# Two-layer cross-attention transformer on one core: tokens turned by a transposing DMA, fp16 query products, and VectorE making the low parts

## Chip, core and metric

One of the eight cores of a Trainium2 chip runs one program. The metric is device time in microseconds (us), the median of several runs. TensorE (PE) multiplies, VectorE (DVE) reduces and combines, ScalarE (ACT) applies functions, GpSimd (POOL) does elementwise work on SBUF, and SyncE (SP) issues most DMAs. Each engine works through its own queue in order and waits on semaphores.

## What is computed

x is 8 sequences of 512 tokens by 256 features; the context has the same shape. Two layers follow one another (mask all ones in the data given, biases of the projections left out here):

```python
x = x + attention0(layernorm(x), ctx_1024, mask)   # 16 heads of 16; softmax(q k / 4) v, then w_O
x = x + ffn0(layernorm(x))                         # 256 -> 1024, relu, 4 of 16 blocks kept by a router, -> 256
x = x + attention1(layernorm(x), ctx_1024)
x = x + ffn1(layernorm(x))                         # 256 -> 1024, exact gelu, -> 256
```

## The kernel before

A run is one sequence in one layer, so there are 16 runs (r = 0 to 7 in layer 0, 8 to 15 in layer 1). The program is a list of steps t, each of eight slots s, and every engine walks the same list: a step handles one group of four heads of one run, so four steps make a run and 64 steps the attention. In each slot TensorE makes two score products with the keys on the partitions (`key_scores`, L577, exponentials by ScalarE, L790) and two with the queries on the partitions (`query_scores`, L562, row maxima by VectorE, L926), and in every second slot the product with the values (`times_v`, L591). Score banks of PSUM come from a ring of seven, of five while layer 0's feed-forward runs or the attention has ended. A table written by the planner (`turn_tables`) gives each product its bank and whom it has to wait for.

Beside this, at fixed places of a run's four steps, stand the projections: q and k (`project`, L619, f32, two products of 512 columns each, k of 128), values (`project_v`, L630) and outputs (`project_o`, L642). ScalarE copies q and k out (`projected`, L816), GpSimd splits them into an f16 high and low part (`parts`, L1212 and L1214), and SP writes these to an image in DRAM and reads them back as the stack from which the scores are made.

The feed-forward product of layer 0 runs one to three runs behind the attention, from step 12 to 44: eight chunks of 128 hidden columns a run, at slots 0, 4, 8, 12, 18, 22, 26 and 30 of the run's 32. A chunk is `first_product` (L677, six f16 products of 512 columns: high by high, high by low, low by high, in two halves of the contraction), a relu by ScalarE (`hidden`, L845), a cast to f16 and a subtraction by GpSimd (`hidden_halves`, L1236 and L1238), and the second product (`second_product`, L695). Layer 1's feed-forward comes behind the attention as a tail of eight steps (`TAIL` = 66), one run each; there ScalarE makes the high part (L853) and VectorE the low part (`hidden_low`, L971).

Ahead of each attention and each feed-forward run stands a layer norm: statistics by VectorE (`statistics`, `averages`, L954 and L961), then `normalise` on GpSimd in one go (L1178 to L1191). TensorE turns the normalised tokens, features onto the partitions: `turn` (L606), two halves of four f32 transposes of 128x128. ScalarE copies a half out: `turned_x` (L802) to f32 `xnT` for the query, `turned_xf` (L808) to `xraw` for the feed-forward, which GpSimd then splits (`token_halves`, L1227 and L1229) into `xnTf`. `add_bias` (L1201) adds a bias to the residual on GpSimd. The scales of the f16 weights are found by VectorE for each layer (`weight_maxima`, `part_maxima`, `whole_maxima`, `all_scales`) and applied by GpSimd (`weight_halves`).

Of the kernel before, what the change touches and what calls it, by code (L numbers as in the profile page):

```python
# [34 lines left out]
def merged(nc, ins, out, B, S, D, FF):  # L35
# [115 lines left out]

    def scales_at(t):

        return W_AT.index(t - 5) if t - 5 in W_AT else None
# [8 lines left out]
    def slot_turns(t, s):  # L163
# [11 lines left out]
        r = at_step(t, TURN)  # L175
        if r is not None and s in (0, 4):
            yield ("x", r, s // 4), "act", 0
        if project_at(t, s) is not None:
            yield ("p", *project_at(t, s)), "act", 1
        r = ffn_at(t, F_TURN, -1)  # L180
        if r is not None and s in (3, 5):
            yield ("y", r, s // 4), "act", 0
# [64 lines left out]
    XTURN = [KF["x" if kind == "a" else "y", r, 1] for _, (kind, r) in XSEQ]  # L247

    with ExitStack() as ctx:
# [26 lines left out]
        xnT = sb("xnT", [P, KT, S], F32)  # L276
# [26 lines left out]
        xraw = sb("xraw", [P, KT, 2 * P], F32)  # L303
# [4 lines left out]
        xnTf = sb("xnTf", [P, 2, 2, KT, S], F16)  # L308
        hT = sb("hT", [P, 3, 2, S], F16)
        piece_max = sb("piece_max", [P, 2, 4], F32)  # L310
        part_max = sb("part_max", [P, 2, 4], F32)
        whole_max = sb("whole_max", [4, 1], F32)
        largest = sb("largest", [P, 2, 4], F32)
        power = sb("power", [P, 2, 4], F32)
        inverse = sb("inverse", [P, 2, 4], F32)
        up = sb("up", [P, 2, 4], F32)
        down = sb("down", [P, 2, 4], F32)
# [14 lines left out]
        onesf = probs[:, 2, 1, 0:P]  # L332

# [18 lines left out]
        whi, wlo, xfhi, xflo = sem("whi"), sem("wlo"), sem("xfhi"), sem("xflo")  # L352
        hhi, hlo = sem("hhi"), sem("hlo")
        piece, part, scaled, upd = sem("piece"), sem("part"), sem("scaled"), sem("upd")
        SCALED = (9, 16)
# [18 lines left out]
        def _(sp):  # L374
# [11 lines left out]
            def load_wq(l):  # L386
                if l > 0:
                    sp.wait_ge(kfilled, KF["p", B - 1, 1, 0] + 1)
                sp.dma_start(wq[:, :, :], ins["wq"][l].rearrange("(k p) c -> p k c", p=P)).then_inc(wq_in, 16)
# [95 lines left out]
            for t in range(T_FIRST + 1, T_LAST + 1):  # L485
                r = at_step(t, LOAD)
                if r is not None and 0 < r < B:
                    load_x(r)

# [22 lines left out]
                if g is not None and g % 2 == 1:  # L512
                    sums_in(g // 2)
                if t in W_AT:
                    load_w(W_AT.index(t))
                r = at_step(t, PROJ - 1)
                if r is not None and r > 0:
                    load_c(r)
                if t == TB * B + PROJ - 2:
                    load_wq(1)  # L520
# [16 lines left out]
        def _(pe):  # L537
# [62 lines left out]
            def turn(key, kind, r, half_):  # L600

                pe.wait_ge(xnd, TB * XI[kind, r] + 2 * half_ + 2)
                bank = bank_of((key, r, half_))
# [6 lines left out]
            def project(r, m, kind):  # L610
                if m == 0 and kind == 0:
                    pe.wait_ge(wq_in, 16 * (layer_of(r) + 1))
                    pe.wait_ge(kdrained, KD["x", r, 1] + 1)
# [3 lines left out]
                bank = bank_of(("p", r, m, kind))  # L617
                for k in range(KT):
# [27 lines left out]
            def logits(r):  # L646
                pe.wait_ge(wlo, 1)
                pe.wait_ge(xflo, 2 * (r + 1))
                bank = bank_of(("l", r))
                for m, (a, b, k) in enumerate((a, b, k) for a, b in ((0, 0), (0, 1), (1, 0)) for k in range(KT)):  # L650
                    last = pe.matmul(bank[0:NB, :], rw[:, a, k, :], xnTf[:, r % 2, b, k, :], start=(m == 0), stop=(m == 5))
# [16 lines left out]
            def first_product(r, c):  # L668
                if c == 0:
                    pe.wait_ge(xflo, 2 * (r + 1))  # L670
# [5 lines left out]
                for m, (a, b, k) in enumerate((a, b, k) for a, b in ((0, 0), (0, 1), (1, 0)) for k in range(KT)):  # L676
                    last = pe.matmul(bank, w1[:, a, k, c * P:(c + 1) * P], xnTf[:, r % 2, b, k, :],  # L677
# [23 lines left out]
            def largest_turned(l):  # L701
                pe.wait_ge(part, 3 * (l + 1))
                bank = bank_of(("w", l))
                pe.transpose(bank[0:4, 0:P], part_max[:, l, :], ident_sb[:, :]).then_inc(qfilled, 1)

            def largest_spread(l):
                emptied(("w", l))
                bank = bank_of(("u", l))
                pe.matmul(bank[:, 0:4], whole_max[:, :].to_broadcast([4, P]), ident_sb[0:4, 0:4],
                          start=True, stop=True).then_inc(qfilled, 1)  # L710

            def step(t, masked):
                for s in range(8):
# [13 lines left out]
                    r = at_step(t, TURN)  # L727
                    if r is not None and s in (0, 4):
                        turn("x", "a", r, s // 4)
                    if project_at(t, s) is not None:  # L730
                        project(*project_at(t, s))
                    r = ffn_at(t, F_TURN, -1)
                    if r is not None and s in (3, 5):
                        turn("y", "f", r, s // 4)
# [50 lines left out]
        def _(act):  # L785
# [12 lines left out]
            def turned_x(r, half_):  # L798
                act.wait_ge(kfilled, KF["x", r, half_] + 1)
                if r > 0:  # L800
                    act.wait_ge(kfilled, KF["p", r - 1, 1, 0] + 1)
                act.copy(xnT[:, :, 2 * half_ * P:(2 * half_ + 2) * P].rearrange("p k (t c) -> p t k c", t=2),  # L802
                         ps[:, BANK["x", r, half_], :].rearrange("p (t k c) -> p t k c", t=2, k=KT)).then_inc(kdrained, 1)

            def turned_xf(r, half_):
                act.wait_ge(kfilled, KF["y", r, half_] + 1)
                need(act, xflo, 2 * r + half_, 2 * r + half_)
                act.activation(xraw[:, :, :].rearrange("p k (t c) -> p t k c", t=2),  # L808
                               ps[:, BANK["y", r, half_], :].rearrange("p (t k c) -> p t k c", t=2, k=KT), ACT.Copy,
                               scale=X_SCALE).then_inc(kdrained, 1)  # L810

            def projected(r, m, kind):
# [3 lines left out]
                act.activation(q32[:, :], ps[:, BANK["p", r, m, kind], :], ACT.Identity,  # L816
# [509 lines left out]
```

## Time and profile before

| | before |
|---|---|
| median of 3 runs | 1337.32 us (1337.20 to 1337.42) |
| profiled execution | 1337.85 us |
| its span | 1336.0 us |
| mean granted clock of TensorE | 0.991 of full |
| TensorE matmul busy | 1239.1 us, 93% |
| VectorE, ScalarE, GpSimd busy | 852.5, 806.5, 610.2 us |
| DMA moved | 111.63 MB, mean 84 GB/s |

The span runs from the first to the last instruction of the profiled execution, which takes about 2 us more than that. A page of the profile gives busy times, a chain of waits and groups of instructions; the timeline gives single instructions with their start and length, and in brackets the idle time of the engine just before and what ended it. Matmuls are pipelined, so the time of one is read from its start to the start of the next.

### The profile page before, as it was taken

To read this page: it belongs to the slowest core of one execution; us is meant where nothing else is said; L and a number is where in the kernel's file an instruction comes from. 1 tells how busy PE (TensorE), PEld (TensorE's weight loads), DVE (VectorE), ACT (ScalarE), POOL (GpSimd) and SP (SyncE) were. 2 spreads that over 40 slices of the span, in tenths; PEclk is the share of its full clock that TensorE was granted. 3 is DMA by queue.
4 is the path that set the end of the run, shared out by engine and by line. 5 is a ranking of instruction groups with operands and counts; after the bars stand their busy time and mean duration, and the time that the engine had idled before them with its cause. 6 is when DMAs were issued, how large, how long until landed. Compare 5 with 4: busy or idle time off the path is not lost. (4 is left out here: it accounts for less than half of the span.)

```text
span 1336.0 us, 22415 instructions
## 1 busy us (share of the span) xinstructions
PE 1239.1 (93%) x7620; PEld 501.6 (38%) x7676; DVE 852.5 (64%) x1643; ACT 806.5 (60%) x1491; POOL 610.2 (46%) x741
## 2 busy tenths in 40 slices
PE   4799999999999999999999999989999998999998
PEld 1222324333343333433334333332232332467665
DVE  3898876576565655656656565678787788344343
ACT  1277675555555556555555655667677678865664
POOL 7335863644536455354443543336452210554450
PEclk9799999999999999999999999999999999999999
DMA  6543444332323314233141332424344351110000
GB/s 172 142 111 102 118 131 123 87 82 70 100 48 84 85 59 102 61 84 81 60 104 39 84 77 61 116 66 116 90 122 113 90 116 57 42 33 33 17 33 32
DMA packets 103284, 111.63 MB, mean 84 GB/s; under 512 B 19456, under 2 KB 81664, under 8 KB 103168
## 3 DMA queue, kind: packets, MB, share of 16 engines
q1 hardware_dynamic: 90272, 92.32, 27.3%
q10 hardware_dynamic: 12896, 17.84, 4.1%
q8 instruction: 64, 1.05, 0.3%
q14 instruction: 52, 0.43, 0.1%
HBM read 63.21 MB, written 46.66 MB: 82 GB/s over the span
## 5 line engine op out<-in xcount | busy, mean ns | idle before, releaser
L926 DVE TENSOR_REDUCE nmax<-ps 128x1 bf16<-128x512 f32 x1024 | 652.7, 686 | 348.1 <-PE ps L562 346.1
L790 ACT ACTIVATE probs<-ps 128x512 f32<-128x512 f32 x1024 | 551.5, 596 | 407.2 <-PE ps L577 406.6
L591 PE MATMUL ps_o<-probs,v_sb 128*32 128x512 f32 x2048 | 273.3, 604 | 9.8 <-ACT oraw L822 6.0
L562 PE MATMUL ps<-stack 48*128 48x512 f16 x1024 | 217.2, 384 | 13.9 <-DMA stack<-img 8.4
L695 PE MATMUL ps<-w,hT 128*128 128x256 f16 x1536 | 209.1, 274 | 8.2 <-DVE x_sb L979 4.8
L577 PE MATMUL ps<-stack 49*128 49x512 f16 x1024 | 203.7, 386 | 13.4 <-ACT probs L790 4.4
L677 PE MATMUL ps<-xnTf,w 128*128 128x512 f16 x768 | 187.1, 380 | 4.4 <-ACT probs L790 3.4
L577 PEld LDWEIGHTS ps<-stack 49*128 49x128 f16 x1024 | 49.8, 93 | 328.4 <-issue 154.8
L695 PEld LDWEIGHTS ps<-w,hT 128*128 128x128 f16 x1536 | 136.2, 98 | 94.3 <-issue 58.4
L1236 POOL CAST hT<-h 128x512 f16<-128x512 f32 x64 | 39.0, 610 | 181.4 <-ACT h L845 181.4
L971 DVE SCALAR_TENSOR_TENSOR hT<-h,up,hT 128x512 f16<-128x512 f32 x64 | 53.7, 839 | 105.6 <-ACT hT L853 105.5
L1212 POOL CAST qhl<-q 128x512 f16<-128x512 f32 x64 | 39.2, 612 | 149.9 <-ACT q L816 146.5
L677 PEld LDWEIGHTS ps<-xnTf,w 128*128 128x128 f16 x768 | 69.8, 98 | 89.1 <-issue 17.9
L848 ACT ACTIVATE h<-ps,b,down 128x512 f32<-128x512 f32 x64 | 49.7, 777 | 64.2 <-PE ps L677 64.2
L1178 POOL TENSOR_SCALAR rstd<-mv 128x4 f32<-128x4 f32 x32 | 7.7, 241 | 170.4 <-DVE mv L961 170.1
L1221 POOL TENSOR_TENSOR oT<-num,rbc 128x512 f32<-128x512 f32 x32 | 40.6, 1269 | 95.4 <-DMA num<-oscr 90.1
L562 PEld LDWEIGHTS ps<-stack 48*128 48x128 f16 x1024 | 57.5, 95 | 54.5 <-DVE nmax L926 15.5
L1214 POOL TENSOR_TENSOR qhl<-q,qhl 128x512 f16<-128x512 f32 x64 | 74.1, 1158 | 5.2
L1238 POOL TENSOR_TENSOR hT<-h,hT 128x512 f16<-128x512 f32 x64 | 74.0, 1156 | 5.2
L1191 POOL TENSOR_SCALAR xn<-x_sb,rstd 128x256 f32<-128x256 f32 x128 | 73.5, 586 | 5.5 <-issue 5.2
L619 PE MATMUL ps<-cT,wk 128*128 128x512 f32 x128 | 65.1, 632 | 9.3 <-DMA cT<-in_ctx 9.3
L630 PE MATMUL ps<-wv,cT 128*128 128x256 f32 x256 | 66.5, 404 | 3.9 <-DVE nmax L926 3.9
(107 smaller groups left out, 1131.9 us busy)
## 6 DMA issues: line engine op xcount, KB each, us to landing
img<-qhl SPq DMA_DIRECT2D x192, 128.0 KB
stack<-img SPq DMA_DIRECT2D x62, 384.0 KB, 5.9
oscr<-oraw ACTq DMA_DIRECT2D x64, 256.0 KB, 4.0
rbc<-rscr SPq DMA_DIRECT2D x32, 256.0 KB
num<-oscr SPq DMA_DIRECT2D x32, 256.0 KB
cT<-in_ctx SPq DMA_DIRECT2D x15, 512.0 KB, 3.7
x_sb<-in_x SPq DMA_DIRECT2D x8, 512.0 KB, 4.7
out<-x_sb SPq DMA_DIRECT2D x8, 512.0 KB, 2.9
```

Of the source, the lines that this page charges most:

```text
L562: last = pe.matmul(out_ap, stack[rows, q, qt * P:(qt + 1) * P], stack[rows, k, :], start=True, stop=not masked)
L577: last = pe.matmul(out_ap, stack[rows, k, kt * P:(kt + 1) * P], stack[rows, q, :], start=True, stop=not masked)
L591: last = pe.matmul(ps_o[32 * j:32 * (j + 1), :], v_sb[:, r % 2, kt * H + (g % TB) * G + j, :], probs[:, n % 3, j, :], start=(kt == 0), sto ...
L619: last = pe.matmul(bank, (wq, wk)[kind][:, k, m * P:(m + 1) * P], xnT[:, k, :] if kind == 0 else cT[:, k, :], start=(k == 0), stop=(k == K ...
L630: last = pe.matmul(bank[:, tt * D:(tt + 1) * D], cT[:, k, at], wv[:, k, :], start=(k == 0), stop=(k == KT - 1))
L677: last = pe.matmul(bank, w1[:, a, k, c * P:(c + 1) * P], xnTf[:, r % 2, b, k, :], start=(m == 0), stop=(r >= B and m == 5))
L695: last = pe.matmul(ps_t[:, y_bank(r) + tt // 2, tt % 2, :], hT[:, n % 3, a, tt * P:(tt + 1) * P], w2[:, b, c, :], start=(c == 0 and m == 0 ...
L790: act.activation(probs[:, e % 3, j, :], ps[:, BANK["e", g, kt, j], :], ACT.Exp, scale=1.0 / DH**0.5).then_inc(kdrained, 1)
L926: dve.tensor_reduce(nmax[:, g % 2, c:c + 1], ps[:, BANK["s", g, qt, pair, a], :], AX_X, ALU.max).then_inc(qdrained, 1)
L1191: pool.tensor_scalar(xn[:, tt, :], x_sb[:, rows_of(r) + tt, :], rstd[:, 2, tt:tt + 1], rstd[:, 1, tt:tt + 1], ALU.add, ALU.mult).then_inc( ...
L1214: pool.tensor_tensor(qhl[:, kind, 1, :], q32[:, :], qhl[:, kind, 0, :], ALU.subtract).then_inc(qlo, 1)
L1238: pool.tensor_tensor(hT[:, n % 3, 1, :], h32[:, n % 2, :], hT[:, n % 3, 0, :], ALU.subtract).then_inc(hlo, 1)
```

## The change

- The 31 turns behind the first one leave TensorE. `normalise` now scales by 2048, and two further stages on GpSimd cast the tokens to f16 (`xh`, high) and subtract (low); one DMA on SP's queue turns all of it (128 partitions x 2048 f16) into `xaT` or `xfT`. The two copies of ScalarE per turn and `token_halves` go.
- `normalise` is issued in four stages, in slots 4, 6, 7 of the step and 0 of the next (attention), in 6, 7, 0, 2 (layer-0 feed-forward) or in 0 to 3 (tail). The layer-0 feed-forward statistics come earlier.
- The query product of runs 1 to 15 is six f16 products in place of two f32 ones. The query weights get a scale of their own (a third set of scales, the first found in step -1) and are split by GpSimd at steps 1 and 28; `load_wq(1)` moves to step 2.
- Moving operands from `xaT` and `xfT` are read as four pieces of 128 columns.
- The low part of a hidden chunk of layer 0 is made by VectorE too (one subtraction), no longer by GpSimd.

```diff
+    def stage_at(t, s):
+        r = at_step(t, STATS)
+        if r is not None and s in (4, 6, 7):
+            return "a", r, (4, 6, 7).index(s)
+        r = at_step(t, STATS + 1)
+        if r is not None and s == 0:
+            return "a", r, 3
+        r = at_step(t, F_STATS)
+        if r is not None and r < B and s in (6, 7):
+            return "f", r, s - 6
+        r = at_step(t, F_STATS + 1)
+        if r is not None and r < B and s in (0, 2):
+            return "f", r, 2 + s // 2
+        r = ffn_at(t, F_TURN, -1)
+        if r is not None and r >= B and s < 4:
+            return "f", r, s
+        return None
...
+            def turn(kind, r):
+                i = XI[kind, r]
+                sp.wait_ge(xhlo, i)
+                if kind == "a" and r > 1:
+                    sp.wait_ge(kfilled, KF["p", r - 1, 1, 0] + 1)
+                if kind == "f" and r > 1:
+                    sp.wait_ge(kfilled, KF["h", r - 2, NC - 1] + 1)
+                dst = xaT[:, :, :, :, :] if kind == "a" else xfT[:, r % 2]
+                sp.dma_start(dst.rearrange("p t h k c -> p (t h k) c"), xh[:, :, :, :].rearrange("p t h d -> p (t h d)"),
+                             transpose=True).then_inc(xtd, 16)
...
+                r = at_step(t, TURN)
+                if r is not None and r > 0:
+                    turn("a", r)
+                r = ffn_at(t, F_TURN, -1)
+                if r is not None and r >= B:
+                    turn("f", r)
...
                     sums_in(g // 2)
+                r = ffn_at(t, F_TURN, -1)
+                if r is not None and r < B:
+                    turn("f", r)
...
+                if kind == 0 and r > 0:
+                    for i, (a, b, k) in enumerate((a, b, k) for a, b in ((0, 0), (0, 1), (1, 0)) for k in range(KT)):
+                        last = pe.matmul(bank.rearrange("p (t c) -> p t c", t=TB), wqh[:, a, k, m * P:(m + 1) * P],
+                                         xaT[:, :, b, k, :], start=(i == 0), stop=(i == 5))
...
-                    last = pe.matmul(bank, w1[:, a, k, c * P:(c + 1) * P], xnTf[:, r % 2, b, k, :],
+                    last = pe.matmul(bank.rearrange("p (t c) -> p t c", t=TB), w1[:, a, k, c * P:(c + 1) * P], xfT[:, r % 2, :, b, k, :],
...
             def hidden_low(r, c):
                 n = NC * r + c
                 dve.wait_ge(hhi, n + 1)
-                dve.scalar_tensor_tensor(hT[:, n % 3, 1, :], h32[:, n % 2, :], up[:, 1, 3:4], hT[:, n % 3, 0, :],
+                if r < B:
+                    dve.tensor_tensor(hT[:, n % 3, 1, :], h32[:, n % 2, :], hT[:, n % 3, 0, :], ALU.subtract).then_inc(hlo, 1)
+                    return
+                dve.scalar_tensor_tensor(hT[:, n % 3, 1, :], h32[:, n % 2, :], up[:, 2, 3:4], hT[:, n % 3, 0, :],
...
-                    if 8 * t + s - 1 in F_AT and F_AT[8 * t + s - 1][0] >= B:
+                    if 8 * t + s - 1 in F_AT:
                         hidden_low(*F_AT[8 * t + s - 1])
...
+                if stage == 2 and i > 0:
+                    pool.wait_ge(xnd, TB * (i + 1))
+                    need(pool, xtd, 16 * (i - 1), i - 1)
+                    pool.tensor_copy(xh[:, :, 0, :], xn[:, :, :]).then_inc(xhhi, 1)
+                if stage == 3 and i > 0:
+                    pool.wait_ge(xhhi, i)
+                    pool.tensor_tensor(xh[:, :, 1, :], xn[:, :, :], xh[:, :, 0, :], ALU.subtract).then_inc(xhlo, 1)
...
-            def hidden_halves(r, c):
+            def hidden_high(r, c):
                 n = NC * r + c
                 pool.wait_ge(kdrained, KD["h", r, c] + 1)
                 need(pool, yp, n - 2, n - 2)
                 pool.tensor_copy(hT[:, n % 3, 0, :], h32[:, n % 2, :]).then_inc(hhi, 1)
-                pool.wait_ge(hhi, n + 1)
-                pool.tensor_tensor(hT[:, n % 3, 1, :], h32[:, n % 2, :], hT[:, n % 3, 0, :],
-                                   ALU.subtract).then_inc(hlo, 1)
```

## Rows read from the trace of the kernel before

**Rows 1.** The page, part 1: busy us, share of the span, instructions.
```profile
PE 1239.1 (93%) x7620; PEld 501.6 (38%) x7676; DVE 852.5 (64%) x1643; ACT 806.5 (60%) x1491; POOL 610.2 (46%) x741
```

**Rows 2.** The page, part 4: the chain that ended last, by line.
```profile
PE ps L695 7%; PE ps L677 7%; PE ps_o L591 6%; PE ps L577 4%; PE ps L619 3%; PE ps L562 3%; PE ps L642 2%; ACT probs L790 2%; PE ps L630 2%; DVE nmax L926 1%; PE ps L606 1%; DVE x_sb L942 0%; ACTq L828 0%; ACT q L816 0%; PE ps L598 0%
```

**Rows 3.** Busy time by stretch: us, PE, PEld, DVE, ACT, POOL, PEclk, DMA share, GB/s.
```profile
710.00:785.00 75.00, 71.71 (x440) 27.00 (x446) 42.83 (x88) 43.00 (x83) 38.04 (x45) 1.00 0.30 77
952.40:1008.30 55.90, 52.27 (x320) 16.39 (x316) 44.49 (x79) 39.58 (x79) 30.09 (x42) 1.00 0.42 106
1200.00:1336.00 136.00, 130.31 (x909) 90.38 (x906) 54.95 (x95) 75.22 (x103) 50.46 (x55) 0.99 0.08 28
```

**Rows 4.** Timeline of PE, layer 0 with feed-forward: start us, us, engine, line, tiles.
```profile
800.26 0.66 PE L606 MATMUL ps<-ident_sb,xn 128*128 128x128 f32 x4
...
800.80 1.47 PE L677 MATMUL ps<-xnTf,w 128*128 128x512 f16 x6
...
820.56 1.98 PE L619 MATMUL ps<-xnT,wq 128*128 128x512 f32 x4
...
822.47 0.39 PE L577 MATMUL ps<-stack 49*128 49x512 f16 x2
```

**Rows 5.** Timeline of PE, layer 1 without feed-forward.
```profile
987.42 0.63 PE L606 MATMUL ps<-ident_sb,xn 128*128 128x128 f32 x4 [0.53 <-DVE x_sb L942]
```

**Rows 6.** Timeline of PE in the tail.
```profile
1159.49 1.46 PE L677 MATMUL ps<-xnTf,w 128*128 128x512 f16 x6
1160.78 1.47 PE L695 MATMUL ps<-w,hT 128*128 128x256 f16 x12
1162.09 1.46 PE L677 MATMUL ps<-xnTf,w 128*128 128x512 f16 x6
```

**Rows 7.** Timeline of PE, layer 0: a wait for a low part.
```profile
798.29 0.50 PE L695 MATMUL ps<-w,hT 128*128 128x256 f16 x3 [0.41 <-POOL hT L1238]
```

**Rows 8.** Timeline of POOL and DVE at the start of the tail.
```profile
1155.73 3.21 POOL L1191 TENSOR_SCALAR xn<-x_sb,rstd 128x256 f32<-128x256 f32 x4 [0.17 <-issue]
1155.81 0.75 DVE L971 SCALAR_TENSOR_TENSOR hT<-h,up,hT 128x512 f16<-128x512 f32 x1 [7.40 <-ACT hT L853]
...
1162.37 1.16 POOL L1229 TENSOR_TENSOR xnTf<-xraw,xnTf 128x512 f16<-128x512 f32 x1
1162.55 1.52 DVE L971 SCALAR_TENSOR_TENSOR hT<-h,up,hT 128x512 f16<-128x512 f32 x1 [0.73 <-ACT hT L853]
```

**Rows 9.** Timeline of POOL and DVE around the third chunk of a layer-0 run.
```profile
721.62 0.61 POOL L1236 CAST hT<-h 128x512 f16<-128x512 f32 x1 [6.42 <-ACT h L845]
...
722.76 1.29 DVE L926 TENSOR_REDUCE nmax<-ps 128x1 bf16<-128x512 f32 x2 [1.19 <-PE ps L562]
...
723.42 2.35 POOL L1201 TENSOR_TENSOR x_sb<-x_sb,bo_b 128x1024 f32<-128x1024 f32 x1
```

**Rows 10.** DMA issues: tiles, queue, count, KB each, median us to landing.
```profile
stack<-img SPq DMA_DIRECT2D x62, 384.0 KB, 5.9
...
cT<-in_ctx SPq DMA_DIRECT2D x15, 512.0 KB, 3.7
...
rscr<-rec SPq DMA_DIRECT2D x32, 16.0 KB, 1.4
```

**Rows 11.** Timelines of SP, PE and POOL: when turned tokens could leave and are needed.
```profile
749.60 0.62 SPq L455 DMA_DIRECT2D den<-oscr  x1
...
760.94 1.46 PE L651 MATMUL ps<-xnTf,rw 128*16 128x512 f16 x6
...
1039.84 2.16 POOL L1191 TENSOR_SCALAR xn<-x_sb,rstd 128x256 f32<-128x256 f32 x4 [0.18 <-issue]
...
1057.80 1.96 PE L619 MATMUL ps<-xnT,wq 128*128 128x512 f32 x4 [0.53 <-ACT probs L790]
```

**Rows 12.** Timeline of POOL and PE at the start of the tail.
```profile
1144.17 2.17 POOL L1191 TENSOR_SCALAR xn<-x_sb,rstd 128x256 f32<-128x256 f32 x4 [0.17 <-issue]
...
1152.74 2.76 PE L677 MATMUL ps<-xnTf,w 128*128 128x512 f16 x12 [1.01 <-POOL xnTf L1229]
```

More of the change, by code:

```diff
@@ L815, in projected @@
                 need(act, qlo, u, u)
[L816 to L817 removed]
+                bias = bqk[:, layer_of(r), 2 * m + kind:2 * m + kind + 1]
+                if kind == 0 and r > 0:
+                    if m == 0 and r % B <= 1:
+                        act.wait_ge(scaled, SCALED[layer_of(r)])
+                    act.activation(q32[:, :], ps[:, BANK["p", r, m, kind], :], ACT.Identity, bias=bias,
+                                   scale=down[:, layer_of(r), 4:5]).then_inc(kdrained, 1)
+                else:
+                    act.activation(q32[:, :], ps[:, BANK["p", r, m, kind], :], ACT.Identity, bias=bias).then_inc(kdrained, 1)
             def take_o(g):
@@ L1106, in _ @@
                     r = ffn_at(t, F_STATS, -2)
-                    if r is not None and s >= TB:
+                    if r is not None and r < B and s in (1, 2, 4, 5):
+                        statistics("f", r, (1, 2, 4, 5).index(s))
+                    if r is not None and r < B and s == 6:
+                        averages("f", r)
+                    if r is not None and r >= B and s >= TB:
                         statistics("f", r, s - TB)
                     r = ffn_at(t, F_TURN, -1)
-                    if r is not None and s == 0:
+                    if r is not None and r >= B and s == 0:
                         averages("f", r)
@@ new lines, in normalise @@
+            def normalise(kind, r, stage):
+                i = XI[kind, r]
+                if stage == 0:
+                    pool.wait_ge(mvd, TB * (i + 1))
+                    pool.tensor_scalar(rstd[:, 0, :], mv[:, :, 1], EPS, X_SCALE**-2, ALU.add, ALU.mult).then_inc(var1, 1)
+                    need(pool, xnd, TB * i, i)
+                    pool.tensor_scalar(rstd[:, 2, :], mv[:, :, 0], -1.0, None, ALU.mult).then_inc(negd, 1)
+                    pool.wait_ge(var1, i + 1)
+                    pool.tensor_tensor(rstd[:, 1, :], rstd[:, 0, :], half[:, :], ALU.pow).then_inc(rsd, 1)
+                if stage == (1 if i > 0 else 0):
+                    pool.wait_ge(negd, i + 1)
+                    pool.wait_ge(rsd, i + 1)
+                    if i == 1:
+                        pool.wait_ge(kfilled, KF["x", 0, 1] + 1)
+                    if i > 0:
+                        need(pool, xhlo, i - 1, i - 1)
+                        before_kind, before_r = XSEQ[i - 1][1]
+                        if before_kind == "f" and before_r < B:
+                            pool.wait_ge(qfilled, QF["t", before_r] + 1)
+                    for tt in range(TB):
+                        pool.tensor_scalar(xn[:, tt, :], x_sb[:, rows_of(r) + tt, :], rstd[:, 2, tt:tt + 1], rstd[:, 1, tt:tt + 1],
+                                           ALU.add, ALU.mult).then_inc(xnd, 1)
+                if stage == 2 and i > 0:
[5 more added lines that the diff above has]
+                    pool.tensor_tensor(xh[:, :, 1, :], xn[:, :, :], xh[:, :, 0, :], ALU.subtract).then_inc(xhlo, 1)
@@ L1249, in _ @@
                         parts(*project_at(u // 8, u % 8))
-                    r = at_step(t, STATS)
-                    if r is not None and s == TB:
-                        normalise("a", r)
+                    if stage_at(t, s) is not None:
+                        normalise(*stage_at(t, s))
                     if t == TURN and s == 0:
@@ L1272, in _ @@
                         divide(g // 2)
+                    if t == 1 and s == 0:
+                        query_weights(0)
+                    if t == TB * B + PROJ - 2 and s == 0:
+                        query_weights(1)
                     if t == W_AT[0] + 6 and s == 0:
```

256 lines of the change are left out of this document (119 added, 137 removed).

## Prediction

> **What bounds the kernel now.** I read the page's busy times first: TensorE's matmuls fill 93% of the span [rows 1]. The chain of waits ends in TensorE lines almost alone [rows 2], and stalls of the other engines hardly appear in it. So work taken from TensorE shortens the run, unless another engine is close behind. The table by stage says where that holds [rows 3]. In a layer-0 stretch with the feed-forward product running beside the attention, TensorE is busy 71.7 of 75 us and VectorE 42.8: wide room. In a layer-1 stretch without it, TensorE has 52.3 of 55.9 us and VectorE 44.5: there VectorE is close. In the tail TensorE is alone with its second bound far off.
>
> **TensorE's turns.** 15 of 16 attention turns and all 16 feed-forward turns leave TensorE, 31 turns of two halves. One half (four 128x128 transposes) holds TensorE from 800.26 until the next group starts at 800.80, 0.54 us; I take 0.5 [rows 4]. By place: 15 turns lie in the layer-0 stretch with feed-forward (8 attention, 7 feed-forward): 15 x 2 x 0.5 = 15.0 us. 8 lie in the tail; the first of them meets a TensorE that waits anyway, 7 count: 7.0 us. The other 8 (7 attention, 1 feed-forward) lie in stretches without feed-forward. There a turn starts after 0.53 us of waiting for VectorE, which has four maxima and an output addition to catch up with [rows 5]: VectorE sets the pace, so the gain is between 0 and 0.5 us a half. I take 0.15, near the lower end because of that row: 2.4 us.
>
> **The query product.** Two f32 products a call (four instructions) hold TensorE from 820.56 to 822.47, 1.91 us [rows 4]. Six f16 products of 512 columns take 1.29 us in the tail (1159.49 to 1160.78) [rows 6]. 30 calls x 0.6 = 18.0 us. In both kinds of stretch VectorE and ScalarE idle during this product, so this gain is whole.
>
> **The moving operand in four pieces** of 128 columns is new, for the first product, the router and the query: 768 + 48 + 180 instructions. No row has it. Twelve instructions of 256 columns take 1.30 us, the columns of six of 512 [rows 6], so shorter runs cost nothing: I take 0. The far end is the f32 transpose, 128 columns in 0.13 us [rows 4]: four of these in place of 0.22 us would be 0.3 us x 996, some 300 us. I keep it only among the cases outside the range; nothing here points to it.
>
> **GpSimd's order.** A normalisation now issues in four stages, with feed-forward casts between them. Before, the whole of it stood ahead of one cast a run, and TensorE waited 0.41 us for that chunk's low part [rows 7]. 8 runs: 3.3 us back. Of GpSimd's own work, 64 subtractions and the halves of the turned tokens go; two operations on 128x1024 per turn and three for each layer's query weights come. The sum is about even, in an engine idle half the time.
>
> **VectorE's low parts.** 64 subtractions with two SBUF inputs go onto VectorE's queue in layer 0, each behind that slot's maxima and waiting for GpSimd's cast; the next slot's maxima stand behind it, and TensorE waits for those to get its banks back. The nearest row for one is the tail's, 0.75 us [rows 8]. The cover: VectorE idles 1.19 us before the next maxima, and the cast ends at 722.23 while those start at 722.76 [rows 9]. A low part that ends at 723.0 is 0.2 us late, inside that slack. This goes for seven chunks of eight, which GpSimd leaves alone or follows with short work. Behind the third chunk of a run GpSimd goes straight on to the 2.35 us bias addition [rows 9]. If that takes the SBUF access first, the low part starts at 724.6, ends near 725.2, and the maxima are 2.5 us late: 2.5 - 1.2 of slack = 1.3 us of TensorE, 8 x 1.3 = 10.4 us. The bounds are 0 and that. The tail has both cases: a VectorE instruction of two SBUF inputs that starts 0.08 us behind a GpSimd one runs its normal 0.75 us, and one that starts 0.18 us behind takes 1.52 us, until the other has ended and 0.5 more [rows 8]. Here GpSimd issues without a wait and VectorE through a semaphore, so I expect some 0.13 us between them and, between two ends, take the blocked case, since the row that was blocked is a two-input GpSimd instruction as well.
>
> The Trainium skill (SBUF — State Buffer, Who interferes with whom) says that whichever of two such instructions issues first keeps the shared pair for its whole length. By that the cost is the 10.4 us; by the row with 0.08 us it would be 0.
>
> **The transposing DMA.** 31 transfers of 512 KB, SBUF to SBUF. No row shows one. The nearest are 512 KB from HBM, 3.7 us to landing, and 384 KB in 1 KB pieces, 5.9 us [rows 10]. I take 6 us. It costs nothing while it lands in time. On SP's queue the layer-0 feed-forward turn stands behind the read of the sums, issued at 749.60 and done by 750.2; the router product that needs it starts at 760.94: 10.7 us of room [rows 11]. The attention turn without feed-forward: scaling done at 1042.0, cast and subtraction on 128x1024 (twice 0.61 [rows 9] and twice 1.16 [rows 8]) until 1045.5, query product at 1057.8: 12.3 us [rows 11]. In the tail a step is eight slots of 2.6 us [rows 6], 20.8. Of these GpSimd needs at most 3.2 for the scaling [rows 8], 3.5 for the two halves, 2.4 for the bias addition [rows 9] and under 2 for the small statistics: 10 us remain. What SP holds behind its wait (sums, images) is due later than these.
>
> At the start of the tail nothing covers it: scaling ends at 1146.3, + 3.5 = 1149.9, + 6 = 1156, against the first product at 1152.74 now [rows 12]: 3.3 us lost.
>
> The layer-0 query scale on VectorE before the first step, the weight halves at step 1 and ScalarE's 31 x 2 fewer copies touch nothing on the path: at the head TensorE and VectorE wait for images, and ScalarE idles. I cost them at 0.
>
> **Sum.** 15.0 + 7.0 + 2.4 + 18.0 + 3.3 = 45.7 gained, 10.4 + 3.3 = 13.7 lost: 32.0 net. The profiled execution took 1337.85 us (span 1336.0); less 32.0 that is 1305.8. The median of the three runs lies 0.5 below it, so 1305 us.
>
> **Rivals.**
> (a) VectorE gets the access first each time, no stall behind the bias addition: 10.4 less, 1295 us. For it: the 0.08 us row. Against: the 0.18 us row. Chance 0.20.
> (b) Slower: the transposing DMA works block after block. It decides where products wait for the turned tokens. A small transfer of 16 KB lands in 1.4 us [rows 10]; 16 blocks of 128x128 at that would be 22 us. Then the layer-0 feed-forward turns stall TensorE 11.3 us x 8, the attention turns without feed-forward 9.7 x 7, seven tail steps 12 each, the tail's start 16 more: some 258 us, about 1563. The gain is used up where 8(L-10.7) + 7(L-12.3) + 7(L-10) + (L-6) reaches 32, at a landing of L = 12.2 us. Against it: every 400 to 500 KB transfer here lands in half that. Chance 0.13.
> The Trainium skill (VectorE: DVE Perf Modes, The three transpose paths) gives 1309 ns for one 128x128 block through the DMA; sixteen in a row would by this estimate be 21 us, this rival. Its page Advanced Engine Details and Errata (X-Bar Transpose (TRN2)) calls such DMAs as fast as regular ones, the 6 us above. No run yet shows either.
> (c) VectorE's wait for GpSimd stalls TensorE at all 64 chunks, for its whole 0.75 us each: 48.0 in place of 10.4, 1343 us. For it: TensorE's scores have few banks to run ahead in. Against: the 1.19 us of slack. Chance 0.07.
> (d) The query product does not get cheaper, because six weight loads come out in the open: 18 less gained, 1323 us. Against: the first product's loads are hidden. Chance 0.04.
>
> **Numbers.** The forecast itself, 1300 to 1318, has 0.56; its ends are the 0 to 0.5 us of the turns beside VectorE (+5.6 and -2.4) and half the blocked stalls. 0.2%, 2.7 us, is about what a measurement of this kernel can tell. Faster: 0.56 + 0.20 + 0.04 = 0.80. Same: 0.04, the parts of (b) and (c) near their break-even. Slower: the rest of (b) and (c), 0.16. The range runs from below (a), 1290, to 1345, above (c); it leaves out most of (b), what is beyond (a) and the far end of the moving operand, some 0.18.
>
> **What would show it.** Right: no transposes on TensorE behind the first run, L619's query line replaced by six f16 products in 1.3 to 1.4 us, a layer-0 run of 75 us shortened by 3 less the stall, VectorE's low parts 0.7 us but near 3 us once a run, the transposing DMA landing in under 10 us. Wrong: idle TensorE ahead of the router or query products (b), first-product matmuls over 0.25 us apart, or VectorE as the releaser of TensorE in most layer-0 slots (c).

## The result, and the profile after

The median fell from 1337.37 us (1337.20 to 1339.22) to 1329.27 us (1326.30 to 1329.56): 8.1 us, a ratio of 0.9927 [0.9911, 0.9943]. The forecast was 1305 us, 32 us faster. The sign held and the time lies in the range given; the size does not. The profiled execution took 1329.13 us, its span is 1327.4 us, 8.6 less than before. Mean granted clock 0.981 (0.991 before); VectorE busy 927.1 us, GpSimd 592.2, 127.83 MB moved.

What was bought is there. First the page's busy times, to be held against [rows 1]:

```profile
PE 1217.8 (92%) x7442; PEld 479.3 (36%) x7491; DVE 927.1 (70%) x1715; ACT 778.4 (59%) x1429; POOL 592.2 (45%) x681
```

TensorE's timeline in layer 0, the query product and what follows it, against the 1.91 us of [rows 4]:

```profile
593.29 1.47 PE L666 MATMUL ps<-xaT,wqh 128*128 128x512 f16 x6
594.70 0.39 PE L619 MATMUL ps<-stack 49*128 49x512 f16 x2
```

1.41 us: 0.5 saved a call where the forecast has 0.6. The moving operand in four pieces costs nothing: the six instructions of a first product take 1.29 to 1.31 us or 1.60 to 1.62 from start to start in nearly all calls, in both kernels. The transposing DMA, all 31 of them (nanoseconds in the queue; the last row is issue to landing):

```profile
L450 SPq DMA_TRANSPOSE xfT<-xh x16: 1623/1952/2972, 185.4 to 1289.4; - x16
L450 SPq DMA_TRANSPOSE xaT<-xh x15: 1814/1964/4210, 47.4 to 1040.2; - x15
...
DMA to landing us min/median/max: 4.3/4.3/6.2
```

4.3 us for 512 KB, near the plain load's 3.7 of [rows 10]: rival (b) is out. The trace agrees with the Trainium skill (Advanced Engine Details and Errata, X-Bar Transpose (TRN2)), which calls such DMAs as fast as regular ones. It does not bear out the estimate of 21 us that the prediction worked out, 16 blocks in a row at the 1309 ns for one block of the Trainium skill (VectorE: DVE Perf Modes, The three transpose paths).

So the gain must have been lost again, and a ruler shows where. Once a step TensorE turns the maxima with one small product; its 64 start times, numbered from 0, mark the steps of both kernels. Here the two that bound a run of four steps, before and then after:

```profile
699.46 0.22 PE L598 MATMUL ps<-identb,nmax 128*16 128x128 bf16 x1
...
782.50 0.22 PE L598 MATMUL ps<-identb,nmax 128*16 128x128 bf16 x1
```

```profile
699.83 0.22 PE L640 MATMUL ps<-identb,nmax 128*16 128x128 bf16 x1
...
781.52 0.22 PE L640 MATMUL ps<-identb,nmax 128*16 128x128 bf16 x1
```

83.04 us became 81.69. (The 75 us stretch of [rows 3], which the prediction calls a run, is nine tenths of one.) Up to marker 9 the changed kernel is 1.4 us ahead; from 9 to 12 it loses 6.1; from 12 to 44, with the feed-forward product, it wins 4.5, where the forecast's terms make 17.5 (turns 15.0, 16 of the 30 query calls 9.6, GpSimd's order 3.3, less 10.4); from 44 to 63 it wins 7.4; in the tail 1.4 where 3.7 were forecast. Three places are short, and the trace names a wait at each.

**The third chunk.** GpSimd's, VectorE's and TensorE's timelines, in that order:

```profile
557.50 0.61 POOL L1311 CAST hT<-h 128x512 f16<-128x512 f32 x1 [2.89 <-ACT h L891]
558.07 2.35 POOL L1285 TENSOR_TENSOR x_sb<-x_sb,bo_b 128x1024 f32<-128x1024 f32 x1
...
558.14 2.83 DVE L1016 TENSOR_TENSOR hT<-h,hT 128x512 f16<-128x512 f32 x1 [0.95 <-POOL hT L1311]
560.89 0.41 DVE L998 BATCH_NORM_STATS2 stat<-x_sb 128x6 f32<-128x256 f32 x1
561.23 0.33 DVE L1010 RECIPROCAL rec<-den 128x32 f32<-128x32 f32 x1
561.48 1.22 DVE L968 TENSOR_REDUCE nmax<-ps 128x1 bf16<-128x512 f32 x2
...
562.16 0.39 PE L619 MATMUL ps<-stack 49*128 49x512 f16 x1 [1.31 <-DVE nmax L968]
562.75 0.39 PE L604 MATMUL ps<-stack 48*128 48x512 f16 x1 [0.20 <-DVE nmax L968]
```

The low part starts 0.07 us behind the bias addition and takes 2.83 us. Behind it stand a statistic, which this change moved into that slot, and a reciprocal, and only then the maxima. Of the 64 low parts 47 take 0.69 us, these 8 take 2.83, and 9 that start right behind a division of 1.27 us (those of the eighth chunks and one more) take 1.75.

**Step 10**, once. GpSimd, ScalarE, TensorE:

```profile
173.65 1.26 POOL L1305 TENSOR_TENSOR oT<-num,rbc 128x512 f32<-128x512 f32 x1 [2.25 <-DMA num<-oscr]
174.90 0.93 POOL L1223 TENSOR_SCALAR w1raw<-w1raw,up 128x256 f32<-128x256 f32 x1
...
178.64 1.04 POOL L1273 CAST xh<-xn 128x1024 f16<-128x1024 f32 x1
179.64 1.15 POOL L1293 TENSOR_TENSOR q<-q,rowany 128x512 f32<-128x512 f32 x1
...
182.79 0.69 ACT L863 ACTIVATE q<-ps,bqk 128x512 f32<-128x512 f32 x1 [4.66 <-POOL qhl L1298]
...
183.54 0.61 PE L619 MATMUL ps<-stack 49*128 49x512 f16 x2 [4.77 <-ACT q L863]
```

The division waits for its numerators, which SP issued late (behind the transposing DMA that it waited for); weight halves and the cast of the tokens stand between it and the query's parts; ScalarE cannot empty the next projection before these are made; TensorE stands still for 4.77 us.

**The tail's start**: SP, then TensorE, against [rows 12]:

```profile
1142.53 1.82 SPq L450 DMA_TRANSPOSE xfT<-xh  x1
...
1146.87 5.21 PE L729 MATMUL ps<-xfT,w 128*128 128x512 f16 x12 [3.20 <-DMA xfT<-xh]
1152.01 1.06 PE L633 MATMUL ps_o<-probs,v_sb 128*32 128x512 f32 x8
...
1169.55 0.82 PE L729 MATMUL ps<-xfT,w 128*128 128x512 f16 x3 [0.73 <-DMA xfT<-xh]
```

A wait of 3.20 us, then twelve products in 5.21 us that took 2.76 before, and another 0.73 us a run later.

### The profile page after: what moved, and what is told of

Same layout as the page of the kernel before. It is cut to its first block and busy times, and to the rows that moved or that the text cites. A ratio compares the mean times of both kernels' runs of the same rounds, so it can differ in the third digit from the quotient of the medians.

```text
span 1327.4 us, 21945 instructions
## 1 busy us (share of the span) xinstructions
PE 1217.8 (92%) x7442; PEld 479.3 (36%) x7491; DVE 927.1 (70%) x1715; ACT 778.4 (59%) x1429; POOL 592.2 (45%) x681
## 2 busy tenths in 40 slices
DMA packets 167760, 127.83 MB, mean 96 GB/s; under 512 B 83936, under 2 KB 146144, under 8 KB 167648
## 5 line engine op out<-in xcount | busy, mean ns | idle before, releaser
L604 PE MATMUL ps<-stack 48*128 48x512 f16 x1024 | 233.1, 386 | 23.0 <-DVE nmax L968 9.3
L619 PE MATMUL ps<-stack 49*128 49x512 f16 x1024 | 210.7, 388 | 33.1 <-DVE nmax L968 11.5
L729 PE MATMUL ps<-xfT,w 128*128 128x512 f16 x768 | 189.9, 384 | 7.3 <-DMA xfT<-xh 3.9
L1018 DVE SCALAR_TENSOR_TENSOR hT<-h,up,hT 128x512 f16<-128x512 f32 x64 | 64.6, 1010 | 93.3 <-ACT hT L899 93.2
L1016 DVE TENSOR_TENSOR hT<-h,hT 128x512 f16<-128x512 f32 x64 | 70.8, 1107 | 57.0 <-POOL hT L1311 57.0
L729 PEld LDWEIGHTS ps<-xfT,w 128*128 128x128 f16 x768 | 70.3, 99 | 99.9 <-issue 27.6
L604 PEld LDWEIGHTS ps<-stack 48*128 48x128 f16 x1024 | 62.1, 95 | 79.1 <-DVE nmax L968 38.4
L1268 POOL TENSOR_SCALAR xn<-x_sb,rstd 128x256 f32<-128x256 f32 x128 | 77.9, 620 | 4.4 <-issue 4.3
L1276 POOL TENSOR_TENSOR xh<-xn,xh 128x1024 f16<-128x1024 f32 x31 | 68.8, 2218 | 1.3
```

Source lines behind the costliest of these rows:

```text
L604: last = pe.matmul(out_ap, stack[rows, q, qt * P:(qt + 1) * P], stack[rows, k, :], start=True, stop=not masked)
L619: last = pe.matmul(out_ap, stack[rows, k, kt * P:(kt + 1) * P], stack[rows, q, :], start=True, stop=not masked)
L729: last = pe.matmul(bank.rearrange("p (t c) -> p t c", t=TB), w1[:, a, k, c * P:(c + 1) * P], xfT[:, r % 2, :, b, k, :], start=(m == 0), st ...
L1016: dve.tensor_tensor(hT[:, n % 3, 1, :], h32[:, n % 2, :], hT[:, n % 3, 0, :], ALU.subtract).then_inc(hlo, 1)
L1268: pool.tensor_scalar(xn[:, tt, :], x_sb[:, rows_of(r) + tt, :], rstd[:, 2, tt:tt + 1], rstd[:, 1, tt:tt + 1], ALU.add, ALU.mult).then_inc( ...
L1276: pool.tensor_tensor(xh[:, :, 1, :], xn[:, :, :], xh[:, :, 0, :], ALU.subtract).then_inc(xhlo, 1)
```

## The experiments

Each kernel is the changed one with the edit shown, but for one built on the kernel before. Ratios are to the kernel before (changed kernel 0.9927). Gains by stretch are worked out from the start times of the small product, as above, in each profiled execution; stretches repeat to about 1.5 us between executions, the first two (up to 9, and 9 to 12) only to about 4.

**Bias addition earlier.**

```diff
-                    if r is not None and r > 0 and s == TB:
+                    if r is not None and r > 0 and s == 0:
                         add_bias("a", r)
```

> One edit to the changed kernel: GpSimd's bias addition of the attention moves from slot 4 of its step to slot 0, ahead of the third chunk's cast instead of right behind it. Theory (access): in the changed kernel the low part of the third chunk takes 2.8 us instead of 0.69 because the 2.35 us bias addition holds the SBUF access; behind it stand a statistic and a reciprocal, and only then the maxima that TensorE waits for, some 2.2 us of TensorE a run. Then all low parts behind a third chunk fall to about 0.7 us, the eight stalls go, and the time falls by 8 x 2.2 = 17.6 us, from 1329.3 to about 1312. By the price that the forecast put on it, 1.3 us a run, it would be 1319. Rival (load): what costs is that VectorE has a low part and moved statistics in its queue at all, whoever holds the access: then the stall ahead of the key products stays at 1 us or more and the time stays at 1327 to 1330.

Measured: 1310.57 us, ratio 0.9797 [0.9779, 0.9815], 17.4 us less than the changed kernel (1.30% of 1337.4). All 8 low parts of third chunks take 0.69 us. The stretch 12 to 44 gains 21.7 instead of 4.5. Theory confirmed, the forecast's price of 10.4 is not.

**The same order, one wait more.**

```diff
             def add_bias(kind, r):
+                if kind == "a" and B > r - 4 >= 0:
+                    pool.wait_ge(hlo, NC * (r - 4) + 3)
```

> One wait added to the changed kernel, nothing moved: ahead of the bias addition of the attention, where it stands right behind the cast of the third chunk, GpSimd waits until VectorE has made that chunk's low part. Theory (access, decided by who issues first): with VectorE first, the low part takes 0.7 us, GpSimd starts its 2.35 us about 0.8 us later, and an added wait makes the kernel faster by some 17 us, to about 1312. Rival (load of VectorE's queue): the wait changes nothing for VectorE, 1328 to 1331. Rival (the bias addition delays what follows it on GpSimd, whatever VectorE does): slower, by up to 8 x 0.8 us, 1336.

Measured: 1312.29 us, 0.9801 [0.9788, 0.9815]. GpSimd, then VectorE:

```profile
548.85 0.61 POOL L1313 CAST hT<-h 128x512 f16<-128x512 f32 x1 [2.89 <-ACT h L891]
550.27 2.36 POOL L1287 TENSOR_TENSOR x_sb<-x_sb,bo_b 128x1024 f32<-128x1024 f32 x1 [0.81 <-DVE hT L1016]
...
549.50 0.69 DVE L1016 TENSOR_TENSOR hT<-h,hT 128x512 f16<-128x512 f32 x1 [0.95 <-POOL hT L1313]
550.11 0.42 DVE L998 BATCH_NORM_STATS2 stat<-x_sb 128x6 f32<-128x256 f32 x1
```

An added wait of 0.81 us makes the kernel 16.9 us faster: VectorE's place in its queue and its work are as in the changed kernel, and only who goes first differs. This is the page's rule that was weighed in the prediction (the Trainium skill, SBUF — State Buffer, Who interferes with whom); the trace agrees, 0.69 us first and 2.83 second.

**Why 2.2 us a run and not 1.3.** The blocked low part is kept; the statistic and the reciprocal behind it move.

```diff
-                    if r is not None and r < B and s in (1, 2, 4, 5):
-                        statistics("f", r, (1, 2, 4, 5).index(s))
+                    if r is not None and r < B and s in (2, 3, 4, 5):
+                        statistics("f", r, s - 2)
...
-                    if g is not None and g % 2 == 1 and s == 1:
+                    if g is not None and g % 2 == 1 and s == (2 if t % TB == 1 and t in range(*NARROW) else 1):
                         reciprocals(g // 2)
```

> The blocked low part stays as it is in the changed kernel; only what stands between it and the next maxima on VectorE's queue moves: the first feed-forward statistic of a run from slot 1 to slot 2 (the second to slot 3), and the reciprocal of that step from slot 1 to slot 2. It asks which term made the stall 2.2 us a run instead of the forecast's 1.3. Theory (the queue behind the blocked instruction): these two, 0.41 and 0.33 us long with 0.59 us between the starts of the first and of the maxima, are the difference, and the time falls by 8 x 0.6 to 8 x 0.9, 5 to 7 us: ratio to the kernel before 0.988 to 0.989 against 0.9927 for the changed kernel. Rival (the slack of 1.2 us was taken too large, the queue does not matter): within 2 us of the changed kernel, ratio 0.992 or more.

Measured: 1322.65 us, 0.9871 [0.9856, 0.9887], 7.5 us less with some 3 us of uncertainty; by stretches 4.6 (9.1 instead of 4.5 from 12 to 44). VectorE, then TensorE:

```profile
555.79 2.83 DVE L1016 TENSOR_TENSOR hT<-h,hT 128x512 f16<-128x512 f32 x1 [0.95 <-POOL hT L1311]
558.54 1.28 DVE L968 TENSOR_REDUCE nmax<-ps 128x1 bf16<-128x512 f32 x2
...
559.28 0.39 PE L619 MATMUL ps<-stack 49*128 49x512 f16 x1 [0.78 <-DVE nmax L968]
559.88 0.39 PE L604 MATMUL ps<-stack 48*128 48x512 f16 x1 [0.21 <-DVE nmax L968]
```

The maxima come straight behind the low part, and TensorE's wait falls from 1.31 to 0.78 us. The queue behind a blocked instruction is part of its price: 0.6 us a run by the stretches. The rest, 17.2 less 4.6 over eight runs, is 1.6, where the forecast had 1.3. In other words, a blocked low part is 2.1 us longer (2.83 less 0.69): with the queue behind it TensorE loses all of that, without the queue 1.6. So the slack is some 0.5 us at best, where the forecast took 1.2.

**Last weight halves later.**

```diff
-                    if W_AT[0] + 6 <= t < W_AT[0] + 6 + NC // 2 and s in (3, 7):
+                    if W_AT[0] + 6 <= t < W_AT[0] + 6 + NC // 2 and s in (3, 7) and (t, s) != (W_AT[0] + 9, 7):
                         weight_halves(0, 2 * (t - W_AT[0] - 6) + s // 4)
+                    if t == W_AT[0] + 10 and s == 7:
+                        weight_halves(0, NC - 1)
```

> One edit to the changed kernel: the halves of the last pair of feed-forward weights (3.8 us of GpSimd) move from the last slot of step 9 to the last slot of step 10. Theory (queue): the changed kernel loses 7.1 us in step 10, once, because GpSimd reaches the query's parts at 179.6 us instead of 173.5, behind a division that waits for its transfer, these halves and the cast of the tokens, so that ScalarE holds the query back and TensorE stands still for 4.8 us. Without the halves in front the parts come 3.8 us sooner: TensorE's idle falls from 4.8 to 1 us and the total by 4 to 7 us, to 1322 to 1325. Rival (transfers: SP's queue behind the transposing transfer alone makes it late): the idle stays at 3 us or more and the total within 2 us of 1329.

Measured: 1324.52 us, 0.9888 [0.9872, 0.9905], 5.2 us less. The query's parts begin at 173.43 us, as early as before the change, and the 4.77 us are gone; the stretch 9 to 12 goes from -6.1 to +0.1. So the stall was GpSimd's queue. The moved halves are not free either: the router's products of the next step now wait for them, and of the 8.1 us that the edit wins from marker 9 to 10, 1.9 are lost again from 10 to 11.

```profile
183.66 1.24 PE L703 MATMUL ps<-xfT,rw 128*16 128x512 f16 x5 [1.75 <-POOL w L1231]
```

That SP's late issue began it is seen in the trace only; no run took it away.

**First tail normalisation half a step earlier** (in step 64, slots 4 to 7, statistics in its slots 0 to 3).

```diff
+        if t == TAIL - 2 and s >= 4:
+            return "f", B, s - 4
         r = ffn_at(t, F_TURN, -1)
-        if r is not None and r >= B and s < 4:
+        if r is not None and r > B and s < 4:
             return "f", r, s
...
```

> One edit to the changed kernel, at the tail's start: statistics and normalisation of the first tail run are done half a step earlier, ahead of the output addition that VectorE's queue waited 7.3 us for, so that the transposing transfer starts at about 1135 us instead of 1142.5. Theory: the 3.2 us of TensorE's wait for the turned tokens go, and with SP no longer held, the reciprocals go out sooner, the division of the last but one pair comes sooner and the 0.7 us ahead of the second run's first product go too: -3.9 us, to 1325.4. If the slow matmuls behind the wait (12 in 5.2 us instead of 2.8 in the kernel before) come from the wait, another 2.4 us go: 1323. Rival (the tail's start is bounded by the last scores and values, not by the tokens): TensorE then waits for something else at the same place and less than 1 us is won.

Measured: 1322.43 us, 0.9877 [0.9857, 0.9897], 6.7 us less. SP, then TensorE:

```profile
1132.94 1.80 SPq L452 DMA_TRANSPOSE xfT<-xh  x1
...
1143.53 2.76 PE L731 MATMUL ps<-xfT,w 128*128 128x512 f16 x12
1146.22 1.07 PE L635 MATMUL ps_o<-probs,v_sb 128*32 128x512 f32 x8
```

No wait, and the twelve products take 2.76 us again, at a granted clock of 1.00 (1143.4 to 1149.0): their slowness came with the wait. The tail gains 6.6 instead of 1.4; another 1.8 of this profiled execution's gain lies in the stretch 9 to 12, which the edit does not touch.

**The three together, and a fourth**: the division ahead of the eighth chunk's cast.

```diff
-                    if g is not None and g % 2 == 1 and s == 7:
+                    if g is not None and g % 2 == 1 and s == (6 if t % TB == 3 and t in range(*NARROW) else 7):
                         divide(g // 2)
```

> The three edits tried singly, together: bias addition earlier, last weight halves later, first tail normalisation earlier. Theory (three separate losses at three places, none hiding another): the gains add up, against the changed kernel 17.4 + 5.2 + 6.7 = 29.3 us, so about 1300. Rival (they share a cause, the slower clock behind any long wait of TensorE): the sum is smaller by several us, 1305 or more.

> The same three edits and a fourth: in the steps where GpSimd's division stands right behind the cast of a run's eighth chunk, it is issued one slot sooner, ahead of that cast. In the changed kernel the eighth chunk's low part takes 1.75 us instead of 0.69 behind it. Theory (slack): the 1.06 us more lie inside the 1.2 us for which VectorE idles ahead of its next maxima, no statistic stands between, so the low parts fall to 0.7 us and the time stays within 2 us of the kernel with three edits. Rival (any blocked low part reaches TensorE in full): 8 x 1.06 = 8.5 us less than with three edits.

Measured: three edits 1302.64 us, 0.9721 [0.9705, 0.9737]: 27.6 us less than the changed kernel, so the three losses add up. Four edits 1297.94 us, 0.9681 [0.9665, 0.9698]. The fourth is worth some 5 us (3.8 by the stretch 12 to 44), between theory and rival: of the 1.06 us of a blocked eighth low part the slack takes about half, and some 0.5 us a run reach TensorE. In this profiled execution the stretch 9 to 12 still loses 3.2 us: the router's products wait 1.81 us for the moved weight halves, and the granted clock around that wait is 0.80 (179 to 190 us); with the weight halves moved alone it was 1.00 (180 to 190).

**Low parts on GpSimd again.**

```diff
-                    if 8 * t + s - 1 in F_AT:
+                    if 8 * t + s - 1 in F_AT and F_AT[8 * t + s - 1][0] >= B:
                         hidden_low(*F_AT[8 * t + s - 1])
...
                 pool.tensor_copy(hT[:, n % 3, 0, :], h32[:, n % 2, :]).then_inc(hhi, 1)
+                pool.wait_ge(hhi, n + 1)
+                pool.tensor_tensor(hT[:, n % 3, 1, :], h32[:, n % 2, :], hT[:, n % 3, 0, :],
+                                   ALU.subtract).then_inc(hlo, 1)
```

> The changed kernel with one part undone: the low parts of the layer-0 hidden values are made by GpSimd again (64 subtractions of 1.16 us, straight behind their casts), VectorE makes only the tail's. Everything else of the change stays. Theory (access): no VectorE instruction with two SBUF inputs stands behind the casts any more, so the eight stalls of 2.2 us go as they did with the bias addition moved, about 1312, and the other 56 low parts cost nothing on either engine. Rival (VectorE's load): the 0.69 us of each of the 64 low parts count as well, and the time falls below 1305. Rival (GpSimd's load): with 74 us more on GpSimd the casts and query parts come late and the time stays above 1318.

Measured: 1299.37 us, 0.9700 [0.9683, 0.9716], with the waits of step 10 and of the tail still in it. From 12 to 44 it gains 30.9: 9.2 more than with the bias moved. The access theory alone does not give this number: 3.8 of the 9.2 are the eighth chunks, and the other 5.4 are what low parts cost more on VectorE than on GpSimd even when next to none is blocked. Two score products behind the low part of a run's fifth chunk, and two behind the sixth, with four edits (low parts on VectorE):

```profile
488.44 0.74 PE L606 MATMUL ps<-stack 48*128 48x512 f16 x2
...
497.50 0.76 PE L606 MATMUL ps<-stack 48*128 48x512 f16 x2
```

and the same two with the low parts on GpSimd, in the last kernel below:

```profile
483.31 0.38 PE L606 MATMUL ps<-stack 48*128 48x512 f16 x2
...
492.00 0.38 PE L606 MATMUL ps<-stack 48*128 48x512 f16 x2
```

The second product of the pair comes 0.36 us late, too short a wait to be listed as idle. From marker 12 to 44 a pair takes over 0.45 us 23 times out of 254 with four edits, 3 times out of 256 in the last kernel; beyond 0.38 us a pair these add up to 6.8 and 0.8 us, which is about the 5.4. That VectorE is the one they wait for is read from the comparison, not from a row.

**VectorE's low parts alone, on the kernel before.** The edit is the last one the other way round, with the subtraction as in the changed kernel; GpSimd normalises in one go.

> One part of the change alone, on the kernel before: VectorE makes the layer-0 low parts, each behind GpSimd's cast; turns, query product and the order of the rest as before. Theory (access): behind the third chunk of a run the 2.35 us bias addition blocks VectorE here too, but no statistic stands between the low part and the next maxima in this order, so some 1.9 us a run in place of 2.2, 15 us in all; the 0.4 us a run that TensorE waited for GpSimd's low part come back: about 1349 against 1337.4. Forecast's price, 1.3 us a run: 1344. Rival (the loss needs the changed order or the transfers, and does not come from the low parts): 1334 to 1338. Rival (all 64 low parts cost their length): 1370 or more.

Measured: 1388.71 us, 1.0364 [1.0346, 1.0381], 48.8 us slower: only the last expectation holds the number, and its mechanism is not what the trace shows. GpSimd, VectorE, TensorE at a second chunk, and TensorE at the third and the fourth:

```profile
567.23 2.17 POOL L1194 TENSOR_SCALAR xn<-x_sb,rstd 128x256 f32<-128x256 f32 x4 [0.17 <-issue]
569.34 0.61 POOL L1239 CAST hT<-h 128x512 f16<-128x512 f32 x1
...
569.99 0.69 DVE L972 TENSOR_TENSOR hT<-h,hT 128x512 f16<-128x512 f32 x1 [3.41 <-POOL hT L1239]
...
571.34 0.39 PE L577 MATMUL ps<-stack 49*128 49x512 f16 x1 [1.49 <-DVE nmax L926]
...
583.63 0.39 PE L577 MATMUL ps<-stack 49*128 49x512 f16 x1 [1.00 <-DVE nmax L926]
...
596.13 0.39 PE L577 MATMUL ps<-stack 49*128 49x512 f16 x1 [0.47 <-DVE nmax L926]
```

The low part of the second chunk is not blocked, it is 0.69 us long. VectorE waits 3.41 us for a cast that stands behind a whole normalisation on GpSimd, and its maxima wait with it. The eight third chunks are blocked as in the changed kernel (2.83 us), and the halves of the turned tokens and the division block others (22 of 64 low parts take 1.06 or 1.75 us). The longest of these three waits of TensorE is the one behind the normalisation, so its staging, which the forecast credits with 3.3 us, seems to be worth more once the low parts are on VectorE. That is argued, as no run takes the staging alone away, and the share of each wait in the 48.8 us was not separated.

**The best of it**: low parts on GpSimd, weight halves later, tail earlier.

> Three edits together on the changed kernel: layer-0 low parts on GpSimd again, last weight halves one step later, first tail normalisation half a step earlier. Theory (the losses are separate): against the kernel with low parts on GpSimd alone, whose ratio to the kernel before was 0.970, another 5 to 7 us at step 10 and 5 to 7 us at the tail's start go: ratio 0.961, some 52 us faster than the kernel before, and faster than any kernel tried so far. Rival (with 74 us more of subtractions on GpSimd the step 10 queue is late for other reasons): no better than the kernel with four edits, ratio 0.968.

Measured: 1291.77 us, 0.9657 [0.9639, 0.9675], faster than both kernels: 46 us on the one, 36 on the other. That is 5.8 us below low parts on GpSimd alone, where 10 to 14 were expected; the profiled execution shows all of it (+0.5 from 9 to 12, +30.9 from 12 to 44, +8.1 in the tail, span 1286.5), but the five runs reach from 1288.3 to 1297.3, and why is open. The slowest has the lowest granted clock, 0.982 against 0.985 to 0.988.

## Why the prediction was wrong

In spans, from 1336.0 to 1327.4 us:

| stretch by markers | forecast | changed kernel | best kernel |
|---|---|---|---|
| up to 9, and 44 to 63 | +10.8 | +8.7 | +10.0 |
| 9 to 12 | 0 | -6.1 | +0.5 |
| 12 to 44 | +17.5 | +4.5 | +30.9 |
| tail | +3.7 | +1.4 | +8.1 |

The gains were sized well: without the losses 49.5 us in the best kernel's profiled execution (46 by the medians), where turns, query product and GpSimd's order made 45.7. The losses were not: 13.7 forecast, some 41 by the last two columns.

- **The blocked low part** was foreseen, in the right place and by the right mechanism, at near 3 us. Its price was not: "2.5 - 1.2 of slack = 1.3 us of TensorE, 8 x 1.3 = 10.4" left out the statistic and the reciprocal between the low part and the maxima, worth 0.6 us a run. It also counted its slack wrongly: the 2.5 us run from 722.76 on, and VectorE's 1.19 us of idle time end there, so they cannot take up any of it; that as much idle time follows was assumed. Measured 17.4, all of the 2.1 us by which a low part was blocked. The lead was expected at 0.13 us and was 0.07, below the row that ran free at 0.08; only the second reason given, GpSimd's two inputs, pointed the right way. Rival (a) is refuted, 0.07 to 0.08 us behind was blocked each time.
- **The other seven chunks**, "which GpSimd leaves alone or follows with short work", were costed at nothing: the division's 1.27 us blocks the eighth low part, some 4 us in all, and low parts that nothing blocks cost 5.4 us. Rival (c) named the second mechanism at nine times this price.
- **GpSimd's order** was settled with "The sum is about even, in an engine idle half the time", so step 10 was left at nothing. It cost 5.2 us, as far as moving one pair of weight halves wins it back: the feed-forward weight halves of steps 6 to 9 stand where the staged normalisation and a late division now stand too. The work was added up, the queue was not walked at the step where most of it meets.
- **The tail's start** was named with 3.3 us. The wait was 3.20, but the slow products behind it and the second run's wait made it 5 to 7.
- **The forecast's own range**: 2.4 and "half the blocked stalls", 5.2, above 1305 give 1313, not the forecast's upper end of 1318; the measured time lies beyond both.
- Right: the turned tokens land in time everywhere else, the operand in four pieces is free, the query product is cheaper (rival (d) is out), the tail's turns are worth about 7 (the tail gains 6.6 to 8.1 in the kernels without its wait).

## What to carry over

The price of a blocked instruction is its delay plus all that stands behind it in its queue up to the instruction someone waits for, less the idle time that comes after the delay and not before it; read that queue slot by slot. When an engine takes work over, look at what the giving engine does just after the hand-over: one wait that lets the taker go first was worth 17 us. And a wait of TensorE can cost more than its length: behind two waits of the changed kernel, of 3.20 and 4.77 us, the products ran at a lower clock.

## Not expected of the hardware

TensorE's clock fell after it had stood still. Granted clock of two stretches of the changed kernel (length; busy time by engine; clock; DMA share; GB/s): behind the 4.77 us of step 10, and behind the 3.20 us of the tail's start.

```profile
183.00:200.00 17.00, 15.62 (x81) 4.17 (x81) 8.94 (x19) 10.45 (x21) 8.73 (x7) 0.81 0.70 154
1146.80:1152.60 5.80, 5.73 (x20) 1.80 (x20) 0.75 (x1) 1.98 (x3) 0.00 (x0) 0.56 0.29 90
```

Of its two levels, 2.4 and 1.2 GHz, 0.56 is nearly the lower one throughout. Twelve products at it took 5.21 us instead of 2.76.

Not every GpSimd instruction keeps VectorE out. In each of eight runs a low part started 0.03 to 0.04 us behind GpSimd's scaling, an operation with one SBUF tensor as input, and took its 0.69 us, while the four scalings took 2.69 or 2.70 us instead of 2.17:

```profile
548.59 2.70 POOL L1268 TENSOR_SCALAR xn<-x_sb,rstd 128x256 f32<-128x256 f32 x4
...
548.62 0.69 DVE L1016 TENSOR_TENSOR hT<-h,hT 128x512 f16<-128x512 f32 x1 [1.04 <-POOL hT L1311]
```

The seventeen that started 0.07 to 0.08 us behind an operation with two inputs were all blocked. Both the lead and the operation count. The tail has scalings with a longer lead, and in the kernel with four edits a low part came 0.03 us behind a cast, which has one input too. In the changed kernel, and then with four edits (the low part's own length is 0.75 us here):

```profile
1172.48 0.56 POOL L1268 TENSOR_SCALAR xn<-x_sb,rstd 128x256 f32<-128x256 f32 x1
...
1172.62 0.96 DVE L1018 SCALAR_TENSOR_TENSOR hT<-h,up,hT 128x512 f16<-128x512 f32 x1 [2.47 <-ACT hT L899]
```

```profile
1126.11 1.04 POOL L1279 CAST xh<-xn 128x1024 f16<-128x1024 f32 x1
...
1126.14 1.55 DVE L1020 SCALAR_TENSOR_TENSOR hT<-h,up,hT 128x512 f16<-128x512 f32 x1 [1.07 <-ACT hT L901]
```

Over all kernels here, 70 of 71 low parts that started at most 0.08 us behind a scaling ran free (0.69 to 0.78 us), and all nine that started 0.11 to 0.25 us behind one took 0.84 to 0.98 us. Behind the cast 0.03 us was enough to be blocked. So who goes first decides here too, but a scaling that has started less than a tenth of a us before does not yet keep VectorE out. The row with 0.08 us in [rows 8] stood behind a scaling, so it was no measure of a bias addition. Why the scaling differs is open.
